# Flamingo block on one Trainium2 core: which weight quarters are split ahead of attention, and in which order the prelude loads its inputs

## The chip, the cores and the metric

The kernel runs on one core of one Trainium2 chip. TensorE (PE) does the matrix products, VectorE (DVE), ScalarE (ACT) and GpSimd (POOL) the rest, and SyncE (SP) issues most transfers; ACT and POOL issue transfers too. The metric is the device time of one execution in microseconds (us), the median of several runs.

## What is computed

```python
x = x + tanh(g_xattn) * attention(layernorm(x), ctx, Wq, Wk, Wv, Wo, bo)   # 4x512 tokens of 256; 64 context rows each; 16 heads of 64
x = x + tanh(g_ffn) * moe(layernorm(x), W1, b1, W2, b2, gate_W, shared_W, shared_b, gamma, beta)

# moe: top 2 of 8 experts per token, hidden 1024
combine = one-hot weights of the two largest softmax(flat @ gate_W), made to sum to 1
out = 0.5 * gelu(flat @ shared_W + shared_b)
for e in range(8):
    out = out + combine[:, e:e+1] * (gelu(flat @ W1[e] + b1[e]) @ W2[e] + b2[e])
out = layernorm(out) * gamma + beta
```

Everything enters and leaves in float32.

## The kernel before

The core walks through four stages: the prelude, attention (16 tiles of 128 tokens), the routing, and the mixture of experts (39 tiles).

**Prelude.** The attention weights are first combined with the context, in 45 groups `n` that go round the eight PSUM banks: n = 0 transposes the context, 1 to 4 (`KT0`) are the keys, 5 to 8 (`QT0`) transpose Wq, 9 to 24 (`A0`) make the score matrix of each head, 25 to 28 (`VT0`) are the values, and 29 to 44 (`VO0`) the products of values and Wo. TensorE fills a bank, and ACT or DVE empties it (`evac`); in the "split" groups, 9 to 24 and 29 to 44, both do, ACT first and DVE after it. Beside that DVE takes the row statistics of all 16 tiles of x for the first layer norm: tiles 0 to 7 between groups 4 and 8, tiles 8 to 15 one by one in groups 29 to 36, with the means after group 37. POOL turns the variances into `rstd` and `nmr` in two parts (`LN1_PARTS`). After group 44, ACT copies the high half of the first transposed tile (`xT_evac`), and DVE makes its low half (`xT_low`), once POOL has made `tgs`, the scale of the attention's output.

**Splitting the experts' weights.** The mixture multiplies in float16 with a high and a low half of each weight. The weights come in 32 quarters `q` of 512 KB, four for each expert, through two staging buffers (`stage`, the parity of q). Each goes through four steps: SP loads it, ACT writes the high half and scales the stage in place (`split_high`, two instructions), POOL writes the low half (`pool_low`, one instruction), and then SP may load quarter q + 2 into the same buffer. ACT takes a quarter in the prelude in every fourth group from n = 13 on (`SPLIT_FROM`); eight are taken so (`QUARTERS * EARLY`). POOL takes quarters 0 to 5 between the two parts of the layer norm (`LN1_AFTER = [0, 6]`), and 6 and 7 after the second.

**Attention.** Every engine runs `step` for i = 0 to 17, with three tiles in flight: scores and exponentials of tile i, transposed probabilities and output of tile i - 1, second layer norm and gate of tile i - 2. `step_quarters` says which quarters a step splits: two in steps 0 and 1 (8 to 11), one in each from step 2 on (10 + i). In ACT's step the order is: evacuation of the transposed probabilities of tile i - 1 (L672), normalised row i - 2 (L677), first exponential, two small evacuations, second exponential (L693), the quarters of the step (L290, L291), `ln1` of tile i + 2 (L602). DVE's low half of the probabilities (L878) waits for L672. In POOL's step the quarters stand behind the division of the probabilities (L492) and the rstd of tile i - 1. SP loads quarters 2 to 11 by `load`, and from 12 on in a loop, with the stores of a normalised row and of its transpose between two loads.

**Order of the transfers.** SP issues, in this order: context, Wk in two halves, Wq, x in four parts, quarters 0 and 1, Wv, Wo. ACT issues nine small ones at the start: two gates, gate_W, bo, gamma, beta, b1, shared_W, shared_b. The first six of these are waited for by the tanh of the gates, ahead of which ACT has group 7, and by POOL, which then makes `tgs` and scales bo, gamma and beta before its first quarter.

## Time and profile before

| | us |
|---|---|
| median of 3 runs | 530.38 |
| lowest and highest run | 529.75, 531.59 |
| profiled execution, its own time | 529.65 |
| its span, from the first to the last instruction | 527.9 |
| PE busy | 450.2 (85%) |
| DVE busy | 353.6 (67%) |
| ACT busy | 308.1 (58%) |
| POOL busy | 275.0 (52%) |

The span is what the trace covers; 1.75 us of the execution lie around it. The stages can be told apart in the trace by their lines: the prelude ends with the first score matmul (L1217) at 55.72 us, attention's steps follow up to about 180 us, and the mixture takes the second half and more. A row of the timeline has the start and the duration in us, then engine, line, operation, output and input, and the number of instructions merged into the row; in brackets stands how long the engine sat idle before it, and what released it.

### The profile page before, as it was taken

How to read it: one execution, taken by the hardware profiler on the slowest of the kernel's cores; microseconds unless marked ns; L12 is line 12 of the kernel's file. 1: busy time of each engine (PE TensorE's matmuls, PEld its weight loads, DVE VectorE, ACT ScalarE, POOL GpSimd, SP SyncE). 2: the span in 40 equal slices, each digit the busy share in tenths (PEclk: the TensorE clock that was granted, in tenths of full speed). 3: DMA queues.
4: the chain of work that ended last, by engine and by line, in shares of the span. 5: the costliest groups of instructions: out<-in, count | busy, mean ns of one | idle time of the engine just before them, and what ended most of it. 6: DMA issues, size and time to landing. Idle time of an engine off the chain costs nothing.

```text
span 527.9 us, 10790 instructions
## 1 busy us (share of the span) xinstructions
PE 450.2 (85%) x2672; PEld 288.2 (55%) x2673; DVE 353.6 (67%) x808; ACT 308.1 (58%) x697; POOL 275.0 (52%) x263
## 2 busy tenths in 40 slices
PE   4898689999999985799999999999999999998000
PEld 3777257676777753546555555555555555554000
DVE  0778689989999459625666666666666666666283
ACT  1699778877788655035555555555555555555040
POOL 4455689888899848303344333333333333432163
PEclk9999999999999998579999999999999999999555
DMA  6943243333233444041222222222222222232432
GB/s 248 371 142 120 80 149 108 104 121 103 92 115 110 124 137 160 20 130 32 40 42 40 40 40 40 40 40 40 40 39 41 39 41 39 39 47 24 133 115 83
DMA packets 35261, 46.26 MB, mean 88 GB/s; under 512 B 3297, under 2 KB 30754, under 8 KB 35106
## 3 DMA queue, kind: packets, MB, share of 16 engines
q1 hardware_dynamic: 26064, 33.82, 19.6%
q0 software_dynamic: 7536, 10.36, 12.2%
q10 hardware_dynamic: 1634, 1.75, 1.1%
q8 instruction: 13, 0.21, 0.2%
q14 instruction: 14, 0.11, 0.1%
HBM read 32.29 MB, written 11.53 MB: 83 GB/s over the span
## 4 chain that ended last, share of the span: by engine, by line
PE 54%; DVE 20%; DMA 7%; POOL 6%; issue 6%; ACT 5%; DVEq 0%; POOLq 0%; SPq 0%; ACTq 0%
PE PS L1350 18%; PE PS L1362 13%; PE PS L1340 7%; PE PS L1366 6%; DVE mx L865 3%; DVE rsum L889 2%; DVE AT L878 2%; DMA stage<-L_ffn_W 2%; PE PS L1198 2%; POOL WE L298 2%; PE PS L1135 2%; DMA acc_rows<-AT,sslot 2%; PE PS L1319 2%; DVE AT L982 2%; POOL AT L492 1%
## 5 line engine op out<-in xcount | busy, mean ns | idle before, releaser
L743 ACT ACTIVATE AT<-PS,b1T 128x128 f32<-128x128 f32 x312 | 88.5, 366 | 93.5 <-PE PS L1340 93.5
L1025 DVE SCALAR_TENSOR_TENSOR AT<-AT 128x512 f16<-128x512 f32 x78 | 54.1, 693 | 82.7 <-ACT AT L748 82.7
L1350 PE MATMUL PS<-WE,R 128*128 x468 | 109.2, 384 | 0.0
L567 POOL DMA_INDIRECT acc_rows<-AT,sslot x39 | 62.9, 1613 | 88.5 <-DVE AT L1053 88.5
L1362 PE MATMUL PS<-WE,AT 128*128 x312 | 103.7, 379 | 3.2 <-ACT AT L748 1.8
L1366 PE MATMUL PS<-WE,AT 128*128 x312 | 85.1, 273 | 0.4 <-DVE AT L1025 0.2
L546 POOL DMA_INDIRECT AT<-xn_rows,gslot x39 | 38.7, 993 | 89.0 <-DVE gslot L999 77.6
L298 POOL TENSOR_TENSOR WE<-stage,WE 128x1024 f16<-128x1024 f32 (+1 forms) x32 | 69.6, 2180 | 19.7 <-ACT stage L291 19.3
L1350 PEld LDWEIGHTS PS<-WE,R 128*128 128x128 f16 x468 | 46.2, 99 | 48.2 <-issue 2.7
L1036 DVE COPY AT<-PS 128x512 f32<-128x512 f32 x78 | 50.0, 682 | 6.2 <-PE PS L1350 5.8
L748 ACT ACTIVATE AT<-AT 128x512 f16<-128x512 f32 x78 | 49.1, 629 | 2.5
L1362 PEld LDWEIGHTS PS<-WE,AT 128*128 128x128 f16 x312 | 30.5, 98 | 34.0 <-issue 5.0
L1340 PE MATMUL PS<-ident,AT 128*128 128x128 f32 x312 | 42.2, 278 | 2.8 <-issue 2.5
L1340 PEld LDWEIGHTS PS<-ident,AT 128*128 128x128 f32 x312 | 33.8, 141 | 14.8 <-issue 13.4
L290 ACT ACTIVATE WE<-stage 128x1024 f16<-128x1024 f32 (+1 forms) x32 | 33.8, 1058 | 7.3 <-DMA stage<-L_ffn_W 7.2
L492 POOL TENSOR_TENSOR AT<-AT,rinv 128x512 f32<-128x512 f32 x32 | 32.7, 1044 | 8.7 <-DVE rinv L893 8.2
L1263 PE MATMUL PS<-WE,AT 128*128 (+1 forms) x128 | 34.9, 273 | 0.8 <-DVE AT L878 0.8
L1217 PE MATMUL PS<-WE,BUF 128*128 128x512 f16 (+1 forms) x128 | 32.8, 378 | 3.0 <-DVE WE L809 2.1
L1264 PE MATMUL PS<-WE,AT 128*128 (+1 forms) x128 | 34.9, 273 | 0.0
L1265 PE MATMUL PS<-WE,AT 128*128 (+1 forms) x128 | 34.9, 273 | 0.0
L1366 PEld LDWEIGHTS PS<-WE,AT 128*128 128x128 f16 x312 | 30.4, 98 | 7.8 <-DVE AT L1025 1.2
L291 ACT ACTIVATE stage<-stage 128x1024 f32<-128x1024 f32 x32 | 33.7, 1052 | 0.0
(172 smaller groups left out, 778.1 us busy)
## 6 DMA issues: line engine op xcount, KB each, us to landing
stage<-L_ffn_W SPq DMA_DIRECT2D x30, 512.0 KB, 3.6
X<-x SPq DMA_DIRECT2D x4, 512.0 KB, 12.8
xn_rows<-BUF SPq DMA_DIRECT2D x16, 128.0 KB, 1.7
XR<-BUF SPq DMA_DIRECT2D x16, 128.0 KB, 2.0
acc_rows<-XR SPq DMA_DIRECT2D x4, 512.0 KB, 3.6
AT<-acc_rows SPq DMA_DIRECT2D x4, 512.0 KB, 5.9
out<-X SPq DMA_DIRECT2D x4, 512.0 KB, 2.9
WE<-L_xattn_Wk SPq DMA_DIRECT2D x2, 512.0 KB, 6.9
```

Source lines behind the costliest of these rows:

```text
L298: pool.tensor_tensor(at(W16[:, :, 1, :], k), stage[:, s, :], at(W16[:, :, 0, :], k), ALU.subtract).then_inc(pool_lo, 1)
L492: pool.tensor_tensor(w, w, r, ALU.mult).then_inc(p_ready, 1)
L546: pool.indirect_dma_start(xs[:, u, :], None, xn2_dram, bass.IndirectOffsetOnAxis(ap=gcol[u], axis=0)).then_inc(ga[u], 16)
L567: pool.indirect_dma_start(acc_dram, bass.IndirectOffsetOnAxis(ap=scol[s], axis=0), ys[:, s, :], None, compute_op=ALU.add).then_inc(sc[s], 16)
L743: m = act.activation(g32[:, j, :], PS[:, 2 + h, P * (j % 4):P * (j % 4 + 1)], ACT.Gelu, bias=b1T[:, bass.ds(e * HC + j, 1)], scale=1 / W_S ...
L748: act.activation(g16[:, 0, 4 * h:4 * h + 4, :].rearrange("p j n -> p (j n)"), g32[:, 4 * h:4 * h + 4, :].rearrange("p j n -> p (j n)"), AC ...
L1025: dve.scalar_tensor_tensor(g16[:, 1, part, :].rearrange("p j n -> p (j n)"), g32[:, part, :].rearrange("p j n -> p (j n)"), H_SCALE, g16[: ...
L1036: dve.tensor_copy(h32[:, BANK * h:BANK * (h + 1)], PS[:, h, :]).then_inc(h_ready, 1)
L1340: m = pe.transpose(PS[:, 2 + h, P * j:P * (j + 1)], h32[:, c0:c0 + P], ident[:, :])
L1350: m = pe.matmul(PS[:, h, :], xsT16[:, a, c, :], wp, start=(n == 0 and a == HIGH), stop=(n == 3))
L1362: pe.matmul(PS[:, 4, :].rearrange("p (a n) -> p a n", a=2), g16[:, HIGH, j, :], w, start=(j == 0), stop=False, skip_group_check=True)
L1366: m = pe.matmul(PS[:, 4, 0:D], g16[:, LOW, j, :], w[:, 0, :], start=False, stop=(j == HC - 1), skip_group_check=True)
```

## The change

Six quarters instead of eight are split in the prelude, so that the steps 0 to 3 of attention take two quarters each (6 to 13); from step 4 on everything is as before. POOL takes quarters 0 to 4 ahead of the second part of the layer norm and quarter 5 behind it, and only then makes `tgs` and scales bo, gamma and beta. Wk is loaded in four quarters, each with a semaphore of its own, instead of two halves. Six of the nine small loads (bo, gamma, beta, b1, shared_W, shared_b) move from ACT's queue, at its start, to SP's, behind Wo and ahead of quarter 2. The tanh of the gates moves from behind group 7 to behind group 25.

```diff
@@ -37,8 +37,9 @@
 BANK = 512
 QUARTERS = 4
 QW = DC * HID * 2 // QUARTERS
-EARLY = 2
-SPLIT_LEAD = 2
+EARLY_Q = 6
+PEELED = 4
+LOOP_Q = 10
 W_SCALE = 256.0
 H_SCALE = 16.0
 A_SCALE = 64.0
@@ -187,7 +188,7 @@
         ld_x = [sem(f"ld_x{b}") for b in range(B)]
-        ld_wk = [sem(f"ld_wk{k}") for k in range(2)]
+        ld_wk = [sem(f"ld_wk{k}") for k in range(4)]
         ld_ctx, ld_wq, ld_wv, ld_wo, ld_small, ld_b2, ld_b1, ld_shared = [
             sem(n) for n in "ld_ctx ld_wq ld_wv ld_wo ld_small ld_b2 ld_b1 ld_shared".split()]
         ldq = [sem(f"ldq{s}") for s in range(2)]
@@ -305,11 +306,8 @@
         def step_quarters(i, g, u):
             if isinstance(i, int):
-                first = QUARTERS * EARLY
-                own = [first + 2 * i, first + 2 * i + 1] if i < 2 else []
-                return own + ([first + QUARTERS + i - SPLIT_LEAD] if i >= SPLIT_LEAD else [])
-            k = i + QUARTERS * (EARLY + 1) - SPLIT_LEAD
-            return [(g + (QUARTERS * (EARLY + 1) - SPLIT_LEAD) // 2 + 1, k)]
+                return [EARLY_Q + 2 * i, EARLY_Q + 2 * i + 1] if i < PEELED else [LOOP_Q + i]
+            return [(g + LOOP_Q // 2 + 1, i + LOOP_Q)]
@@ -333,7 +331,7 @@
             return sum(1 for m in range(n + 1) if not m % 2 or split_group(m))
         LN1_PARTS = [slice(0, 2 * TPB), slice(2 * TPB, TILES)]
-        LN1_AFTER = [0, 6]
+        LN1_AFTER = [0, 5]
         X_GROUP = GROUPS - 3
         SPLIT_FROM = GROUPS - 32
@@ -377,8 +375,8 @@
             sp.dma_start(ctx_sb[:, :, :], ctx_in.rearrange("b k d -> (b k) d").rearrange("(t p) d -> p t d", p=P)
                          ).then_inc(ld_ctx, 16)
-            for k in range(2):
-                part = slice(INNER // 2 * k, INNER // 2 * (k + 1))
+            for k in range(4):
+                part = slice(INNER // 4 * k, INNER // 4 * (k + 1))
                 sp.dma_start(Wk_sb[:, :, part], Wk[:, part].rearrange("(c p) n -> p c n", p=P)
                              ).then_inc(ld_wk[k], 16)
             sp.dma_start(Wq_sb, Wq.rearrange("(c p) n -> p c n", p=P)).then_inc(ld_wq, 16)
@@ -388,7 +386,13 @@
             load(1)
             sp.dma_start(Wv_sb, Wv.rearrange("(c p) n -> p c n", p=P)).then_inc(ld_wv, 16)
             sp.dma_start(Wo_sb, Wo.rearrange("(j p) n -> p j n", p=P)).then_inc(ld_wo, 16)
-            first = QUARTERS * (EARLY + 1)
+            sp.dma_start(bo_bc[:, :], bo.partition_broadcast(P)).then_inc(ld_small, 16)
+            sp.dma_start(tgam[:, :], gamma.partition_broadcast(P)).then_inc(ld_small, 16)
+            sp.dma_start(tbet[:, :], beta.partition_broadcast(P)).then_inc(ld_small, 16)
+            sp.dma_start(b1_rows[:, :], b1.rearrange("e (j p) -> (e j) p", p=P)).then_inc(ld_b1, 16)
+            sp.dma_start(sW[:, :, :], shared_W.rearrange("(c p) n -> p c n", p=P)).then_inc(ld_shared, 16)
+            sp.dma_start(sb_row[:, :], shared_b.rearrange("(a n) -> a n", a=1)).then_inc(ld_shared, 16)
+            first = QUARTERS * 3
             for q in range(2, first):
                 load(q)
@@ -396,7 +400,7 @@
             with sp.Fori(0, B) as b:
                 for v in range(QUARTERS):
                     wait(sp, pool_lo, 4 * b + (first + v - 1))
-                    sp.dma_start(stage_of(v % 2, v), quarter_of(b + (EARLY + 1), v)).then_inc(ldq[v % 2], 16)
+                    sp.dma_start(stage_of(v % 2, v), quarter_of(b + 3, v)).then_inc(ldq[v % 2], 16)
                     i = b * TPB + v
                     wait(sp, xn2_ready, i + 1)
                     sp.dma_start(at(xn2_rows, i), xn2_b[v % 2]).then_inc(st_xn2[v % 2], 16)
@@ -455,27 +459,27 @@
             pool.iota(pad_row[:, :], pattern=[[0, 1]], base=TOKENS + 1, channel_multiplier=1,
                       allow_small_or_imprecise_dtypes=True).then_inc(c_pool, 1)
+            pool.wait_ge(c_half, 1)
+            q = 0
+            for part, tiles in enumerate(LN1_PARTS):
+                while q < LN1_AFTER[part]:
+                    pool_low(pool, q, q % 2)
+                    q += 1
+
+                pool.wait_ge(ln1_mv, part + 1)
+                pool.tensor_tensor(rstd[:, tiles], nmr[:, tiles], mhalf[:, tiles], ALU.pow).then_inc(pchain, 1)
+                pool.wait_ge(pchain, 2 * part + 1)
+                pool.tensor_tensor(nmr[:, tiles], mv[:, tiles, 0], rstd[:, tiles], ALU.mult).then_inc(pchain, 1)
+                pool.wait_ge(pchain, 2 * part + 2)
+                pool.tensor_scalar(nmr[:, tiles], nmr[:, tiles], -1.0, None, ALU.mult).then_inc(ln1_ready, 1)
+            for q in range(LN1_AFTER[1], EARLY_Q):
+                pool_low(pool, q, q % 2)
             pool.wait_ge(tanh_ready, 1)
             pool.wait_ge(ld_small, 16 * 6)
             pool.tensor_scalar(tgs[:, :], tg[:, 0:1], 1 / (P_SCALE * VO_SCALE), None, ALU.mult).then_inc(tgs_ready, 1)
             pool.tensor_scalar(bo_bc[:, :], bo_bc[:, :], tg[:, 0:1], None, ALU.mult).then_inc(bo_ready, 1)
             pool.tensor_scalar(tgam[:, :], tgam[:, :], tg[:, 1:2], None, ALU.mult).then_inc(gb_ready, 1)
             pool.tensor_scalar(tbet[:, :], tbet[:, :], tg[:, 1:2], None, ALU.mult).then_inc(gb_ready, 1)
-            pool.wait_ge(c_half, 1)
-            q = 0
-            for part, tiles in enumerate(LN1_PARTS):
-                while q < LN1_AFTER[part]:
-                    pool_low(pool, q, q % 2)
-                    q += 1
-
-                pool.wait_ge(ln1_mv, part + 1)
-                pool.tensor_tensor(rstd[:, tiles], nmr[:, tiles], mhalf[:, tiles], ALU.pow).then_inc(pchain, 1)
-                pool.wait_ge(pchain, 2 * part + 1)
-                pool.tensor_tensor(nmr[:, tiles], mv[:, tiles, 0], rstd[:, tiles], ALU.mult).then_inc(pchain, 1)
-                pool.wait_ge(pchain, 2 * part + 2)
-                pool.tensor_scalar(nmr[:, tiles], nmr[:, tiles], -1.0, None, ALU.mult).then_inc(ln1_ready, 1)
-            for q in range(LN1_AFTER[1], QUARTERS * EARLY):
-                pool_low(pool, q, q % 2)
             pool.wait_ge(bo_ready, 1)
             pool.wait_ge(gb_ready, 2)
@@ -508,7 +512,7 @@
                                        ).then_inc(rstd2_ready, 1)
                 if not static or i != TILES:
                     for q in step_quarters(i, g, u):
-                        pool_low(pool, q, u if not static or i >= SPLIT_LEAD else q % 2)
+                        pool_low(pool, q, q % 2 if static else u)
                 if not static or i >= 2:
                     wait(pool, xn2_ready, i - 1)
                     pool.tensor_tensor(at(X, i - 2), at(X, i - 2), tbet[:, :], ALU.add).then_inc(x_beta, 1)
@@ -589,12 +593,6 @@
             act.dma_start(tg[:, 0:1], g_xattn.partition_broadcast(P)).then_inc(ld_small, 16)
             act.dma_start(tg[:, 1:2], g_ffn.partition_broadcast(P)).then_inc(ld_small, 16)
             act.dma_start(gW[:, :, :], gate_W.rearrange("(c p) n -> p c n", p=P)).then_inc(ld_small, 16)
-            act.dma_start(bo_bc[:, :], bo.partition_broadcast(P)).then_inc(ld_small, 16)
-            act.dma_start(tgam[:, :], gamma.partition_broadcast(P)).then_inc(ld_small, 16)
-            act.dma_start(tbet[:, :], beta.partition_broadcast(P)).then_inc(ld_small, 16)
-            act.dma_start(b1_rows[:, :], b1.rearrange("e (j p) -> (e j) p", p=P)).then_inc(ld_b1, 16)
-            act.dma_start(sW[:, :, :], shared_W.rearrange("(c p) n -> p c n", p=P)).then_inc(ld_shared, 16)
-            act.dma_start(sb_row[:, :], shared_b.rearrange("(a n) -> a n", a=1)).then_inc(ld_shared, 16)
             def ln1(i, s):
@@ -636,10 +634,10 @@
             for n in range(1, GROUPS):
                 if n % 2 or split_group(n):
                     evac(n)
-                if n == QT0 + 2:
+                if n == VT0:
                     act.wait_ge(ld_small, 16 * 6)
                     act.activation(tg[:, :], tg[:, :], ACT.Tanh).then_inc(tanh_ready, 1)
-                if n >= SPLIT_FROM and (n - SPLIT_FROM) % 4 == 0 and (n - SPLIT_FROM) // 4 < QUARTERS * EARLY:
+                if n >= SPLIT_FROM and (n - SPLIT_FROM) % 4 == 0 and (n - SPLIT_FROM) // 4 < EARLY_Q:
                     q = (n - SPLIT_FROM) // 4
                     split_high(act, q, q % 2)
                 if n == X_GROUP - 3:
@@ -694,7 +692,7 @@
                                    ).then_inc(exp_ready, 1)
                 if not static or i <= TILES:
                     for q in step_quarters(i, g, u):
-                        split_high(act, q, u if not static or i >= SPLIT_LEAD else q % 2)
+                        split_high(act, q, q % 2 if static else u)
                 if static and i + 2 == TPB:
                     act.wait_ge(ln1_ready, 2)
                 if not static or i + 2 < TILES:
@@ -1138,7 +1136,7 @@
             evacuated(pe, 0)
             for n in range(KT0, QT0):
-                pe.wait_ge(ld_wk[2 * (n - KT0) // (JC // 2)], 16)
+                pe.wait_ge(ld_wk[n - KT0], 16)
                 project(n, Wk_sb, 2 * (n - KT0))
             pe.wait_ge(ld_wq, 16)
             for n in range(QT0, A0):
```

## Rows read from the trace of the kernel before

**Rows 1.** Busy time by stretch: length, then PE, PEld, DVE, ACT, POOL with counts, clock, DMA.

```profile
40.00:50.00 10.00, 8.45 (x40) 7.09 (x38) 8.30 (x26) 10.00 (x17) 4.26 (x2) 1.00 0.48 147
```

**Rows 2.** Timeline of TensorE in the prelude.

```profile
7.90 9.59 PE L1135 MATMUL PS<-BUF,WE 128*128 128x256 f32 x32 [2.25 <-DMA WE<-L_xattn_Wk]
...
55.72 1.02 PE L1217 MATMUL PS<-WE,BUF 128*128 128x512 f16 x4 [2.09 <-DVE WE L809]
```

**Rows 3.** Timeline of VectorE in the prelude.

```profile
5.68 0.69 DVE L789 COPY BUF<-PS 128x512 f32<-128x512 f32 x1 [5.54 <-PE PS L1126]
...
43.80 0.67 DVE L809 SCALAR_TENSOR_TENSOR WE<-PS,WE 128x512 f16<-128x512 f32 x1
...
44.73 0.67 DVE L809 SCALAR_TENSOR_TENSOR WE<-PS,WE 128x512 f16<-128x512 f32 x1
...
49.83 0.17 DVE L827 TENSOR_SCALAR nmr<-mv 128x8 f32<-128x8 f32 x1
...
54.43 1.89 DVE L809 SCALAR_TENSOR_TENSOR WE<-PS,WE 128x512 f16<-128x512 f32 x3 [1.57 <-ACT WE L632]
...
56.23 0.41 DVE L851 TENSOR_TENSOR BUF<-PS,BUF 128x256 f16<-128x256 f32 x1
```

**Rows 4.** Timeline of ScalarE, end of the prelude.

```profile
46.98 1.11 ACT L290 ACTIVATE WE<-stage 128x1024 f16<-128x1024 f32 x1
47.94 1.09 ACT L291 ACTIVATE stage<-stage 128x1024 f32<-128x1024 f32 x1
...
55.10 0.47 ACT L608 ACTIVATE BUF<-PS 128x256 f16<-128x256 f32 x1
```

**Rows 5.** Timeline of GpSimd, prelude and steps 0 to 2.

```profile
19.62 0.26 POOL L460 TENSOR_SCALAR tgs<-tg 128x1 f32<-128x1 f32 x1 [12.43 <-ACT tg L641]
19.87 0.94 POOL L461 TENSOR_SCALAR bo_bc<-bo_bc,tg 128x256 f32<-128x256 f32 x1
...
50.07 1.66 POOL L472 TENSOR_TENSOR rstd<-nmr,mhalf 128x8 f32<-128x8 f32 x1 [2.68 <-DVE nmr L827]
...
52.31 4.22 POOL L298 TENSOR_TENSOR WE<-stage,WE 128x1024 f16<-128x1024 f32 x2
...
61.33 2.04 POOL L492 TENSOR_TENSOR AT<-AT,rinv 128x512 f32<-128x512 f32 x2 [4.11 <-DVE rinv L893]
...
72.74 4.22 POOL L298 TENSOR_TENSOR WE<-stage,WE 128x1024 f16<-128x1024 f32 x2
...
81.46 2.13 POOL L298 TENSOR_TENSOR WE<-stage,WE 128x1024 f16<-128x1024 f32 x1
```

**Rows 6.** Busy time by step, from its first score matmul to the next one's: steps 1, 2, 3, 5.

```profile
59.76:69.00 9.24, 6.88 (x47) 4.54 (x48) 6.88 (x14) 7.40 (x12) 6.91 (x5) 1.00 0.22 64
69.00:78.54 9.54, 7.77 (x55) 5.08 (x53) 7.48 (x17) 7.54 (x12) 8.38 (x9) 1.00 0.40 123
78.54:85.99 7.45, 7.12 (x55) 5.23 (x55) 6.82 (x15) 6.62 (x12) 6.56 (x9) 1.00 0.38 124
...
93.20:100.72 7.52, 7.26 (x54) 5.17 (x54) 6.82 (x15) 5.89 (x12) 6.61 (x9) 1.00 0.31 102
```

**Rows 7.** Timeline of ScalarE in attention, steps 2 and 4.

```profile
78.73 1.06 ACT L290 ACTIVATE WE<-stage 128x1024 f16<-128x1024 f32 x1 [1.17 <-DMA stage<-L_ffn_W]
...
88.01 1.09 ACT L672 ACTIVATE AT<-PS 128x512 f16<-128x512 f32 x2 [0.61 <-PE PS L1237]
```

**Rows 8.** Timeline of SyncE, which issues the transfers.

```profile
3.08 8.50 SPq L386 DMA_DIRECT2D X<-x  x4
...
15.21 0.71 SPq L390 DMA_DIRECT2D WE<-L_xattn_Wo  x1
27.34 38.52 SPq L376 DMA_DIRECT2D stage<-L_ffn_W  x9
```

**Rows 9.** Transfers of one kind, KB each, median us from issue to landing.

```profile
stage<-L_ffn_W SPq DMA_DIRECT2D x30, 512.0 KB, 3.6
...
BUF<-ctx SPq DMA_DIRECT2D x1, 256.0 KB, 3.6
```

More of the change, by code:

```diff
@@ L456, in _ @@
                       allow_small_or_imprecise_dtypes=True).then_inc(c_pool, 1)
-            pool.wait_ge(tanh_ready, 1)
-            pool.wait_ge(ld_small, 16 * 6)
-            pool.tensor_scalar(tgs[:, :], tg[:, 0:1], 1 / (P_SCALE * VO_SCALE), None, ALU.mult).then_inc(tgs_ready, 1)
-            pool.tensor_scalar(bo_bc[:, :], bo_bc[:, :], tg[:, 0:1], None, ALU.mult).then_inc(bo_ready, 1)
-            pool.tensor_scalar(tgam[:, :], tgam[:, :], tg[:, 1:2], None, ALU.mult).then_inc(gb_ready, 1)
-            pool.tensor_scalar(tbet[:, :], tbet[:, :], tg[:, 1:2], None, ALU.mult).then_inc(gb_ready, 1)
             pool.wait_ge(c_half, 1)
@@ L476, in _ @@
                 pool.tensor_scalar(nmr[:, tiles], nmr[:, tiles], -1.0, None, ALU.mult).then_inc(ln1_ready, 1)
-            for q in range(LN1_AFTER[1], QUARTERS * EARLY):
+            for q in range(LN1_AFTER[1], EARLY_Q):
                 pool_low(pool, q, q % 2)
+            pool.wait_ge(tanh_ready, 1)
+            pool.wait_ge(ld_small, 16 * 6)
+            pool.tensor_scalar(tgs[:, :], tg[:, 0:1], 1 / (P_SCALE * VO_SCALE), None, ALU.mult).then_inc(tgs_ready, 1)
+            pool.tensor_scalar(bo_bc[:, :], bo_bc[:, :], tg[:, 0:1], None, ALU.mult).then_inc(bo_ready, 1)
+            pool.tensor_scalar(tgam[:, :], tgam[:, :], tg[:, 1:2], None, ALU.mult).then_inc(gb_ready, 1)
+            pool.tensor_scalar(tbet[:, :], tbet[:, :], tg[:, 1:2], None, ALU.mult).then_inc(gb_ready, 1)
             pool.wait_ge(bo_ready, 1)
```

## The prediction, made before the changed kernel ran

> **What bounds the kernel now.** I read the page's busy shares first: no engine is full over the span, so what the change is worth is read from its own two stretches. The second view is the busy time by stretch: late in the prelude ACT works 10.00 of 10 us, while DVE has 8.30 [rows 1]. The timelines say the same: ACT runs without a gap up to `xT_evac`, which ends at 55.57 [rows 4], and the first score matmul follows at 55.72 [rows 2]; DVE stood 1.57 us idle for ACT just before [rows 3]. So ACT sets the end of the prelude, and the two quarters that the change takes out of it are on that path. At the very start the path is another one: TensorE waits 2.25 us for the first half of Wk, starts at 7.90 [rows 2], and DVE and ACT follow its key groups.
>
> The third view is the busy time by step of attention. Steps 1 and 2, as TensorE's first score matmuls delimit them, last 9.24 and 9.54 us, step 3 lasts 7.45 and step 5 7.52 [rows 6]. A quarter split in ACT's step i stands ahead of the evacuation of the probabilities of tile i, so it stretches TensorE's step i + 1: the two long ones are those behind the double splits of steps 0 and 1. In the short ones TensorE is busy for 7.12 to 7.26 us, which is nearly all of them. A step with one quarter is bound by TensorE and DVE, one with two by the splits.
>
> The sums are in times of the profiled execution: 529.65 us, of which 527.9 are span. It lies 0.73 us under the median of the runs, 530.38. A measurement of this kernel can tell about 0.3% from no change, 1.6 us.
>
> **The end of the prelude: a gain of 1.5 us.** A quarter costs ACT two instructions that begin 0.96 and 0.95 us apart [rows 4], 1.9 us, so two give 3.8 us of ACT: `xT_evac` would end near 51.8. But step 0 needs `xT_low` too, which DVE starts at 56.23 [rows 3] behind its own groups and behind `tgs`. What is late next is worked out on those two.
> DVE, groups 30 to 36: evacuation and statistics take 0.93 us a group (from 43.80 to 44.73) [rows 3] and ACT held them up for little more than 0.1 us in all, so the means come at 49.9 instead of 50.00 [rows 3]. Seven groups at 0.60 us follow without a wait: 54.1.
> POOL: the second part of the layer norm takes 2.24 us (50.07 to 52.31), from 49.95 on to 52.2; quarter 5, now behind it, 2.11 (half of 4.22) to 54.3; `tgs` 0.26 [rows 5] to 54.6. DVE begins `xT_low` at 54.7 instead of 56.23: a gain of 1.5 us. Bounds: 1.1 if quarter 5 or `tgs` comes a little late, 2.1 if only DVE's groups counted.
> The other three scalings on POOL, 0.93 us each as the one in [rows 5], used to stand in 12.43 us of idle time. Now they run from 54.6 to 57.4, and the addition of bo after them ends near 58.2. POOL's next work, the first division, was at 61.33 after 4.11 us of idle time [rows 5] and will be at 59.8, so they cost nothing; the cover is 1.6 us.
> The tanh, 25 groups late instead of 7, has its six loads behind Wo. It is not waited for before `tgs`, some 20 us later: nothing. Quarter 7 is loaded when the low half of 5 is written, 54.3, and lands at 57.9 by the 3.6 us of [rows 9], before ACT wants it in step 0 near 61: nothing.
>
> **The start: a gain of 0.4 us.** DVE has the transposed context at 6.37 (5.68 and 0.69) [rows 3], TensorE starts at 7.90, so an earlier first piece of Wk can give at most 1.5 us. It may give nothing: the context, 256 KB, took 3.6 us to land, as long as the median 512 KB quarter [rows 9], so that half the bytes bought no time there. I take 0.4, nearer to that row. All of the prelude behind it hangs on these key groups and moves along. The trace does not show how the first transfers share the path, so both ends stay in the range.
> The Trainium skill (DMA: Bandwidth & Descriptors, "Anatomy of one DMA") fits a transfer with 2.0 us and its bytes at 436 GB/s, which would bring 256 KB 0.6 us before 512 KB, an estimate; the sum would be 0.2 us better by it, and the equal 3.6 us of this trace speak against it.
> The six small loads give the engines that move data to Wq, x and quarters 0 and 1 earlier. No work waits for those by this trace, so nothing.
>
> **Steps 2 and 3: a loss of 3.8 us.** Both now take two quarters. By the periods: the steps behind double splits lasted 9.24 and 9.54, the one behind a single 7.45, so 1.79 + 2.09 = 3.9 us [rows 6]. By a replay in times of before: in step 2 ACT takes the first quarter at 78.73, waiting 1.17 us for its load [rows 7], as quarter 12 did, and ends at 80.6. The second is loaded when POOL ends the low half of the quarter two before it, 72.74 + 4.22 = 76.96 [rows 5], and lands at 80.5, so it follows at once, to 82.5: all that is behind it in ACT is 1.9 us late. In step 3 the exponential is 1.9 late too; its first quarter is loaded at 83.6, when POOL's low half of [rows 5] ends, and lands at 87.2, its second at 85.7 and 89.3. ACT ends the second at 91.2, `ln1` at 91.75, where L672 began at 88.01 after waiting 0.61 us for TensorE [rows 7]: 3.7 us late. Steady steps catch nothing up, as TensorE fills them. I take 3.8. Bounds: 3.0, if half of ACT's wait for TensorE at L672 absorbs some in both steps and the loads come early; 4.6, if POOL, which has two more low halves of 2.13 us each, is the later one.
> The stores of the normalised rows now stand behind quarter 12's load in SP's queue, which waits for step 2's low half, which is one step later than now; their buffers are written again two steps after they are filled: nothing. From step 4 on order and count are as before, and the routing and the mixture only move.
>
> **The sum.** 3.8 - 1.5 - 0.4 = +1.9 us: 531.5 for a profiled execution, 532.3 for the median, 0.36% slower. Its own range, with the three terms from 3.3 to 4.3, 1.2 to 2.0 and 0 to 0.8: 530.9 to 533.5.
>
> **The rivals.**
> The second quarters are hidden (not slower). ACT is busy for 5.89 of the 7.52 us of a steady step [rows 6], so 1.6 us are idle in each, and the prelude's 1.9 stay. If all is absorbed: 528.5; if 0.4 us a step are left, 529.3. For it: the idle time is nearly a quarter's 1.9. Against it: it lies ahead of the exponentials, not where the split stands, and steps 1 and 2 lost their 2 us each. It decides from under 0.95 us a step. Chance 0.13.
> The start gives its whole 1.5 us, as TensorE starts at 6.4 and everything moves: 3.8 - 1.5 - 1.5 = +0.8, 531.2. With the prelude's upper bound of 2.1 it is 530.6. For it: the wait of 2.25 us is real, and smaller first pieces are what it waits for. Against it: the context's 3.6 us. Chance 0.2.
> SP is late with quarter 2. SP issued the four parts of x in 8.50 us, 2.1 each, but Wo in 0.71 [rows 8]. Wo was out at 15.92; two more pieces of Wk make that 17.3 at most. Six small loads at 0.71 end at 21.6, ahead of quarter 2's issue at 26.9 (27.34 less the start's 0.4) [rows 8]; at 2.1 they end at 30.1. Quarter 2 would be 3.1 us late, ACT, which has no gap there, would stand for it, and the result is +5.0: 535.4. It decides from 1.6 us an issue. Against it: the slow issues fell in the time in which ACT issued too, and it no longer does. Chance 0.1.
> The Trainium skill (Trainium Kernel Development and Optimization, "Key Constraints") says that transfers issued by several engines share the same 16 and interleave, so that a second issuer saves only issue time; by that the move to SP takes this saving back, which is the last rival's mechanism, and no more.
> The change as a whole does nothing, since gains and losses cancel: 530.4, chance 0.05.
>
> **How the numbers follow.** The forecast has 0.52 and gives the time, 532.3. Slower by over 0.3% is above 532.0: about 0.4 of the forecast's 0.52 when its range is cut there and the last rival's 0.1, 0.5. Faster is under 528.8: most of the first rival and little else, 0.1. The rest, 0.4, is within. The range leaves out the last rival and the better half of the first: 529.1 to 534.2.
>
> **What would show it.** Right: the first score matmul near 53.8; the key groups from 7.5 on; `xT_low` directly behind `tgs`; TensorE's steps 3 and 4 at 9.3 us, two more long ones behind the first two; step 5's first score matmul (93.20 before) near 95.1, and every later stage as long as before. Wrong: steps 3 and 4 at 7.5 to 8; a wait of ACT for quarter 2's load of more than 0.5 us; the tanh or POOL's scalings holding up `tgs`; a clock of TensorE in routing or mixture that differs, for which nothing in the change gives a reason.

## The result: slower by half a per cent

| | us |
|---|---|
| before, median of 20 runs | 529.79 (526.96 to 532.07) |
| changed, median of 20 runs | 532.82 (529.70 to 536.13) |
| ratio, with its 95% interval | 1.0051 [1.0030, 1.0071] |
| profiled execution of the changed kernel, its span | 532.70, 530.8 |

The forecast was 532.3, slower. The changed kernel is 3.0 us slower where 1.9 were forecast. On the pages VectorE, ScalarE and GpSimd are as busy as before, to within 0.5 us. TensorE is busy for 461.8 us where before had 450.2, and its granted clock differs in two places above all: eights in slices 7 and 8 (80 to 106 us), and 8 and 5 in slices 15 and 16 (186 to 212 us, in the routing), where before had nines and then 9 and 8. Here is the line of the changed kernel, and behind it that of the kernel before:

```profile
PEclk9999998899999985579999999999999999999655
```

```profile
PEclk9999999999999998579999999999999999999555
```

The routing did not become longer by it: from step 7's first score matmul to the first matmul of the mixture the kernels take 119.5 and 119.6 us. What follows is about the first place.

**The start of the changed kernel.** TensorE's timeline, to be held against [rows 2]:

```profile
7.16 9.15 PE L1133 MATMUL PS<-BUF,WE 128*128 128x256 f32 x32 [1.53 <-DMA WE<-L_xattn_Wk]
...
52.28 1.02 PE L1215 MATMUL PS<-WE,BUF 128*128 128x512 f16 x4 [1.05 <-ACT BUF L606]
54.06 0.60 PE L1219 MATMUL PS<-WE,BUF 128*128 128x512 f16 x2 [0.76 <-DVE BUF L849]
```

The key groups begin at 7.16 instead of 7.90, and their 32 matmuls take 9.15 us instead of 9.59. The first score matmul comes at 52.28 instead of 55.72, but the third part of the score waits for DVE until 54.06. DVE's timeline shows what for, against [rows 3]:

```profile
48.72 0.17 DVE L825 TENSOR_SCALAR nmr<-mv 128x8 f32<-128x8 f32 x1
48.80 4.27 DVE L807 SCALAR_TENSOR_TENSOR WE<-PS,WE 128x512 f16<-128x512 f32 x7
53.58 0.42 DVE L849 TENSOR_TENSOR BUF<-PS,BUF 128x256 f16<-128x256 f32 x1 [0.51 <-POOL tgs L479]
54.70 0.69 DVE L863 TENSOR_REDUCE mx<-PS 128x8 f32<-128x512 f32 x1 [0.70 <-PE PS L1219]
```

DVE's last seven groups run without a gap, in one row of 4.27 us, and then `xT_low` (L849) waits 0.51 us for `tgs` and runs at 53.58, 2.65 us ahead of the 56.23 of [rows 3]. GpSimd's timeline, against [rows 5], has the order that makes it so:

```profile
48.97 1.67 POOL L470 TENSOR_TENSOR rstd<-nmr,mhalf 128x8 f32<-128x8 f32 x1 [6.51 <-DVE nmr L825]
...
51.22 2.13 POOL L299 TENSOR_TENSOR WE<-stage,WE 128x1024 f16<-128x1024 f32 x1
53.31 0.24 POOL L479 TENSOR_SCALAR tgs<-tg 128x1 f32<-128x1 f32 x1
...
58.68 2.05 POOL L496 TENSOR_TENSOR AT<-AT,rinv 128x512 f32<-128x512 f32 x2 [1.53 <-DVE rinv L891]
```

The second part of the layer norm, quarter 5, `tgs`, and after the other scalings 1.53 us of idle time are left in front of the first division, so those scalings cost nothing.

**Its steps 1 to 6** (busy time from one step's first score matmul to the next's, columns as in [rows 1], with TensorE's granted clock third from the end):

```profile
57.11:66.35 9.24, 6.88 (x46) 4.54 (x47) 6.88 (x14) 7.47 (x12) 6.95 (x6) 1.00 0.23 65
66.35:75.84 9.49, 7.76 (x55) 5.07 (x53) 7.47 (x17) 7.62 (x13) 8.40 (x9) 1.00 0.34 111
75.84:86.78 10.94, 9.02 (x55) 6.02 (x55) 7.26 (x17) 9.20 (x14) 10.31 (x11) 0.84 0.53 151
86.78:97.45 10.67, 9.03 (x54) 5.94 (x54) 6.80 (x15) 8.26 (x14) 8.63 (x9) 0.84 0.49 160
97.45:104.58 7.13, 7.10 (x55) 5.26 (x54) 6.42 (x13) 4.24 (x9) 4.86 (x7) 1.00 0.13 42
104.58:112.16 7.58, 7.31 (x55) 5.24 (x55) 6.93 (x15) 5.99 (x12) 6.74 (x9) 1.00 0.39 115
```

Steps 1 and 2 are as long as before [rows 6]. Steps 3 and 4 have become 10.94 and 10.67 us, and they alone have a clock of 0.84. At the start of step 3 the changed kernel is 2.70 us ahead (75.84 against 78.54), at that of step 7 it is 3.94 behind (112.16 against 108.22 in the timeline of before): these four steps lost 6.6 us. From there to the first matmul of the mixture the distance stays (231.7 against 227.7 us), and from there to the end of the span the profiled execution gets 1.1 us back (530.8 against 527.9), which the section on the hardware takes up.

TensorE's timeline shows the clock inside step 3, in the output matmuls (L1261 to L1263, 24 of them, all 256 columns):

```profile
81.85 0.44 PE L1251 MATMUL PS<-ident,BUF 128*128 128x128 f32 x2 [1.01 <-ACT BUF L675]
82.12 0.27 PE L1261 MATMUL PS<-WE,AT 128*128 128x256 f16 x1
...
82.78 0.29 PE L1261 MATMUL PS<-WE,AT 128*128 128x256 f16 x1
82.89 0.39 PE L1262 MATMUL PS<-WE,AT 128*128 128x256 f16 x1
83.07 0.42 PE L1263 MATMUL PS<-WE,AT 128*128 128x256 f16 x1
...
86.27 0.30 PE L1263 MATMUL PS<-WE,AT 128*128 128x256 f16 x1
86.41 0.51 PE L1272 MATMUL PS<-gW,BUF 128*128 128x8 f32 x4
```

They begin 0.11 us apart, at the higher of the two levels, 2.4 GHz, and from 82.9 to 86.2 us 0.21 apart, at 1.2 GHz. The group takes 4.29 us (82.12 to 86.41), where in a step without a drop it takes 2.62. The same happens from 93.2 to 96.5. Each drop makes its group 1.67 us longer, 3.3 in all. How much of that the steps pay for is another question, as they also wait for other engines.

### The profile page after: what moved, and what is told of

It reads as the page before. It is cut to its first block, busy times and chain, and to the rows that moved or that the text cites. A ratio compares the mean times of both kernels' runs of the same rounds, so it can differ in the third digit from the quotient of the medians.

```text
span 530.8 us, 10792 instructions
## 1 busy us (share of the span) xinstructions
PE 461.8 (87%) x2672; PEld 294.6 (55%) x2673; DVE 353.6 (67%) x808; ACT 308.6 (58%) x697; POOL 275.1 (52%) x263
## 4 chain that ended last, share of the span: by engine, by line
PE 58%; DVE 14%; issue 5%; POOL 4%; DMA 3%; ACT 3%; DVEq 0%; POOLq 0%; ACTq 0%
PE PS L1348 18%; PE PS L1360 13%; PE PS L1338 7%; PE PS L1364 6%; PE PS L1196 4%; PE PS L1194 3%; DVE mx L863 2%; DVE rsum L887 2%; DVE AT L876 2%; PE PS L1317 2%; POOL WE L299 1%; POOL AT L496 1%; DVE AT L866 1%; PE PS L1261 1%; PE PS L1262 1%
## 5 line engine op out<-in xcount | busy, mean ns | idle before, releaser
L1348 PE MATMUL PS<-WE,R 128*128 x468 | 108.1, 381 | 0.0
L1338 PEld LDWEIGHTS PS<-ident,AT 128*128 128x128 f32 x312 | 33.8, 141 | 14.9 <-issue 13.7
L1261 PE MATMUL PS<-WE,AT 128*128 (+1 forms) x128 | 36.5, 285 | 0.8 <-DVE AT L876 0.8
L1262 PE MATMUL PS<-WE,AT 128*128 (+1 forms) x128 | 36.5, 285 | 0.0
L1263 PE MATMUL PS<-WE,AT 128*128 (+1 forms) x128 | 36.4, 285 | 0.0
```

The costliest lines, as they stand in the source:

```text
L1261: pe.matmul(O_ps, PT16[:, v, HIGH, j, :], high, start=(j == 0), stop=False)
L1262: pe.matmul(O_ps, PT16[:, v, LOW, j, :], high, start=False, stop=False)
L1338: m = pe.transpose(PS[:, 2 + h, P * j:P * (j + 1)], h32[:, c0:c0 + P], ident[:, :])
L1348: m = pe.matmul(PS[:, h, :], xsT16[:, a, c, :], wp, start=(n == 0 and a == HIGH), stop=(n == 3))
```

## The experiments

"Ratio" is that of the kernel to the kernel before, timed beside it, with its 95% interval.

| run | quarters ahead | median us | ratio |
|---|---|---|---|
| changed kernel, again | 6 | 532.60 | 1.0042 [1.0014, 1.0070] |
| new loads alone | 8 | 529.02 | 0.9971 [0.9946, 0.9996] |
| six quarters alone | 6 | 532.53 | 1.0032 [1.0008, 1.0055] |
| Wk pieces alone | 8 | 529.11 | 0.9984 [0.9959, 1.0009] |
| kept busy in steps 2, 3 | 6 | 533.34 | 1.0054 [1.0029, 1.0079] |
| stores apart | 6 | 530.64 | 1.0003 [0.9975, 1.0031] |
| stores apart, again | 6 | 530.26 | 1.0006 [0.9975, 1.0037] |
| new loads, early scalings | 8 | 529.21 | 0.9983 [0.9959, 1.0008] |
| the same with seven | 7 | 531.60 | 1.0042 [1.0015, 1.0069] |
| the same, kept busy ahead of step 0 | 8 | 529.44 | 1.0006 [0.9981, 1.0031] |
| stores apart, early scalings | 6 | 531.52 | 1.0042 [1.0020, 1.0064] |

How long steps 1 to 6 lasted in the profiles, worked out from the starts of the first score matmul of each step in TensorE's timeline; a star marks a step with a drop of the clock:

| run | 1 | 2 | 3 | 4 | 5 | 6 | sum |
|---|---|---|---|---|---|---|---|
| before | 9.24 | 9.54 | 7.45 | 7.21 | 7.52 | 7.50 | 48.5 |
| before, second profile | 9.24 | 9.40 | 7.63 | 7.25 | 7.46 | 7.51 | 48.5 |
| changed | 9.24 | 9.49 | 10.94* | 10.67* | 7.13 | 7.58 | 55.1 |
| changed, again | 9.24 | 9.26 | 9.61 | 10.21 | 7.44 | 7.49 | 53.3 |
| six quarters alone | 9.24 | 9.78 | 8.88 | 12.75* | 7.11 | 7.60 | 55.4 |
| kept busy | 9.24 | 9.86 | 9.37 | 9.99 | 7.45 | 7.48 | 53.4 |
| stores apart | 9.24 | 9.13 | 10.22 | 8.64 | 7.48 | 7.55 | 52.3 |
| stores apart, again | 9.24 | 9.15 | 11.63* | 7.44 | 8.06 | 7.54 | 53.1 |
| stores apart, early scalings | 9.24 | 11.51* | 7.42 | 10.95 | 7.42 | 7.51 | 54.1 |
| new loads alone | 9.67 | 9.50 | 7.59 | 7.21 | 7.53 | 7.47 | 49.0 |

**The changed kernel a second time**, with no edit.

> The changed kernel once more, for a second profile. Its first one is 2.9 us longer than the profile of before: 2.65 us gained up to the first maximum of step 0, about 3.6 lost by the two more double splits, and 3.3 lost because TensorE's granted clock halved twice, for 3.3 us each, in the output matmuls of tiles 2 and 3. Theory A (the four double steps in a row bring these drops on every time): both drops are there again, steps 3 and 4 last 10.7 to 10.9 us, the time is 2.5 to 3.5 us over before. Theory B (the drops are chance of one execution): steps 3 and 4 last about 9.2 us, and the time in other executions comes from elsewhere.

Theory B. The second profile has no drop in prelude and attention (its steps are in the second table), so the drops do not come every time. The median of the kernel is as high as ever, 1.0042. Steps 1 to 6 are 1.8 us shorter together than with the two drops (53.3 against 55.1), and this profiled execution, 530.97 us, lies 1.6 below the median of its runs, so drops may still have a share in the median; the other executions have no profile to tell. Without drops steps 3 and 4 are not 9.2 us each, as Theory B had it, but 9.61 and 10.21. Between the start of step 3 (76.11, 2.43 ahead) and that of step 7 (110.86, 2.64 behind) it loses 5.1 us. ScalarE's timeline of this profile shows what is longer than the forecast's replay:

```profile
76.17 1.06 ACT L291 ACTIVATE WE<-stage 128x1024 f16<-128x1024 f32 x1 [1.04 <-DMA stage<-L_ffn_W]
...
78.46 1.06 ACT L291 ACTIVATE WE<-stage 128x1024 f16<-128x1024 f32 x1 [0.28 <-DMA stage<-L_ffn_W]
...
85.09 1.06 ACT L291 ACTIVATE WE<-stage 128x1024 f16<-128x1024 f32 x1 [0.35 <-DMA stage<-L_ffn_W]
...
88.55 1.06 ACT L291 ACTIVATE WE<-stage 128x1024 f16<-128x1024 f32 x1 [1.46 <-DMA stage<-L_ffn_W]
```

The two quarters of step 2 wait 1.04 and 0.28 us for their loads, those of step 3 0.35 and 1.46. The last is quarter 13. Its load is issued at 83.46:

```profile
81.36 0.36 SPq L403 DMA_DIRECT2D stage<-L_ffn_W  x1
82.00 0.38 SPq L406 DMA_DIRECT2D xn_rows<-BUF  x1
82.54 0.55 SPq L408 DMA_DIRECT2D XR<-BUF  x1
83.46 0.36 SPq L403 DMA_DIRECT2D stage<-L_ffn_W  x1
84.07 0.36 SPq L406 DMA_DIRECT2D xn_rows<-BUF  x1
84.58 0.49 SPq L408 DMA_DIRECT2D XR<-BUF  x1
```

It is there 5.1 us later, when ScalarE begins, where the load of quarter 12, issued at 81.36, took 3.7, and the median load 3.6 [rows 9]. Two loads of 512 KB and four stores of 128 KB are issued within 3.7 us there, as the step's two low halves are done one behind the other and the rows of two tiles have become ready.

**The new order of the transfers alone.**

```diff
-EARLY_Q = 6
-PEELED = 4
+EARLY_Q = 8
+PEELED = 2
...
-        LN1_AFTER = [0, 5]
+        LN1_AFTER = [0, 6]
```

> The changed kernel with eight quarters ahead of attention again: only the order of the transfers, the Wk pieces, the tanh and GpSimd's later scalings are changed from before. Theory A (the loss is all from the two double steps and what they do to the clock): steps 3 and 4 last 7.3 to 7.5 us again without a drop of the clock; the start gives 1.2 us, and tgs behind quarter 7 on GpSimd takes some 0.3 of it, so 528.5 to 529.5 where before has 529.8: 0.1 to 0.3% faster. Rival (the new order of transfers costs something later): same or slower than before.

0.9971 [0.9946, 0.9996], the only interval of the whole study that lies below one. Steps 3 and 4 are 7.59 and 7.21 again. The new order costs nothing later; Theory A holds. `tgs` held DVE up by 0.45 us, and the clock dropped in this profile too, as step 0 began (from 54.9 us), ahead of the steps of the table.

**Six quarters alone**, on the kernel before.

```diff
-EARLY = 2
-SPLIT_LEAD = 2
+EARLY_Q = 6
+PEELED = 4
+LOOP_Q = 10
...
-        LN1_AFTER = [0, 6]
+        LN1_AFTER = [0, 5]
```

> The kernel before with six quarters ahead of attention and nothing else changed. Theory A: the prelude ends 1.5 to 2.1 us earlier, two more steps of 9.2 us cost 3.6, and if the clock drops as in the changed kernel 3.3 more: +1.5 to +2.1 us without the drops, +4.8 to +5.4 with them. Rival (the loss comes from the loads' new order): not slower than before by more than 1.5 us.

1.0032 [1.0008, 1.0055], +1.7 us by the ratio, as Theory A without the drops says; +2.7 by the medians. The quarters alone make the loss. The profile has one drop all the same, in step 4, which lasts 12.75 us. DVE's timeline has `xT_low` without a wait for `tgs`, which GpSimd makes early here, and the first maximum of step 0 2.9 us ahead of the 57.35 of before:

```profile
53.38 0.41 DVE L849 TENSOR_TENSOR BUF<-PS,BUF 128x256 f16<-128x256 f32 x1
54.49 0.69 DVE L863 TENSOR_REDUCE mx<-PS 128x8 f32<-128x512 f32 x1 [0.70 <-PE PS L1219]
```

The score-matrix groups of this profile began 0.45 us ahead of before's by chance (below; 18.71 against 19.16 us in TensorE's timelines), which leaves 2.4 us for the two quarters: somewhat beyond the 2.1 that the forecast gave for the case that only DVE's groups count. (The last kernel with six quarters has no wait for `tgs` either, and comes to 2.0 by the same reckoning: 54.67 and 18.45 us.) Quarter 13 waits 1.56 us for its load, as in the changed kernel.

The two halves do not add up. By their ratios the loads give 0.3% and the quarters cost 0.3%, and together they should be about even; together they measured 0.42 and 0.51% slower. By the medians the halves give +1.9 us and the whole +2.8 and +3.0. With intervals of 0.2 to 0.3% to each side of every ratio this can be chance; whether the two act on each other is open.

**Wk in four pieces alone**, on the kernel before.

```diff
-        ld_wk = [sem(f"ld_wk{k}") for k in range(2)]
+        ld_wk = [sem(f"ld_wk{k}") for k in range(4)]
...
-            for k in range(2):
-                part = slice(INNER // 2 * k, INNER // 2 * (k + 1))
+            for k in range(4):
+                part = slice(INNER // 4 * k, INNER // 4 * (k + 1))
...
-                pe.wait_ge(ld_wk[2 * (n - KT0) // (JC // 2)], 16)
+                pe.wait_ge(ld_wk[n - KT0], 16)
```

> The kernel before with Wk in four pieces and nothing else changed. Theory A (the pieces make the start, the small loads do nothing for it): TensorE's first key matmul at 7.0 to 7.4 us instead of 7.90, the time 0.5 to 1 us below before. Rival (the first piece lands early only because the small loads are out of the way): 7.7 to 7.9 us, no gain.

```profile
6.80 5.48 PE L1135 MATMUL PS<-BUF,WE 128*128 128x256 f32 x14 [1.18 <-DMA WE<-L_xattn_Wk]
```

TensorE starts at 6.80. The pieces alone make the earlier start; moving the small loads is not needed for it. The time, 0.9984 [0.9959, 1.0009], is 0.5 us lower by the medians and not distinguishable from none.

**TensorE kept busy in steps 2 and 3.** Ten matmuls of 512 columns are added in each of the two steps and written to a PSUM bank that nobody reads; the output is unchanged.

```diff
+            def busy(n, u):
+                for _ in range(n):
+                    pe.matmul(PS[:, 7, :], xnT16[u][:, HIGH, 0, :], at(A16[:, :, 0, HIGH, 0:BANK], 0),
+                              start=True, stop=True)
...
...
+                if static and i in (2, 3):
+                    busy(6, u)
                 if not static or i + 1 < TILES:
                     transpose_x(i + 1, v)
+                if static and i in (2, 3):
+                    busy(4, u)
```

> The changed kernel with ten matmuls of 512 columns more in each of the steps 2 and 3 on TensorE, written to a PSUM bank that nobody reads, six ahead of the transposition of the normalised x and four behind it, where TensorE stood idle in steps 3 and 4 of the profile. Theory A (the clock drops because TensorE stood idle just before): no drop, the output matmuls of tiles 2 and 3 start 0.11 us apart throughout, and the time is 1.5 to 3.3 us below the changed kernel's; if the matmuls come ahead of idle time that is elsewhere, at worst one of the drops stays. Rival (the drops hang on the load of the chip or on power, not on idle time): drops as before or longer, and the time is that of the changed kernel or up to 2 us more.

No drop in this profile, but there was none in the changed kernel's second profile either. The time, 1.0054, is the changed kernel's: Theory A's 1.5 to 3.3 us did not come, and the rival's time is the measured one, though without the rival's drops. Steps 3 and 4 are 9.37 and 9.99 long, with 1.46 us of wait for quarter 13: they still wait for ScalarE and its loads. Whether fewer drops were paid for by the twenty matmuls themselves (step 2 lasts 9.86 us where it was 9.26 and 9.49) is not shown; this profiled execution too, 531.71 us, lies 1.6 below the median.

**The stores kept apart from the loads.** In the first pass of SyncE's loop the two stores of row 0 go ahead of quarter 12's load, and quarter 13's load directly behind it.

```diff
...
+            store_loop(0, 0)
+            load_loop(0, 0)
+            load_loop(0, 1)
+            store_loop(0, 1)
+            for v in range(2, QUARTERS):
+                load_loop(0, v)
+                store_loop(0, v)
+            with sp.Fori(1, B) as b:
...
-            with sp.Fori(0, B) as b:
```

> The changed kernel with the first pass of SyncE's loop written out in another order: the two stores of row 0 ahead of quarter 12's load, and quarter 13's load directly behind 12's. Theory A (step 4 lasts 9.9 to 10.2 us, not 9.2, because quarter 13's load takes 5.0 us instead of 3.6 with the four stores beside it, so that ScalarE waits 1.4 us for it): the load takes 3.6 to 4.0 us, ScalarE waits under 0.5 us, and the time is about 1 us below the changed kernel's. Rival (two loads of 512 KB in a row slow each other): the wait stays above 1.2 us and so does the time.

```profile
87.79 1.06 ACT L291 ACTIVATE WE<-stage 128x1024 f16<-128x1024 f32 x1 [0.35 <-DMA stage<-L_ffn_W]
```

ScalarE waits 0.35 us for quarter 13 instead of 1.46, after a load of 4.3 us instead of 5.1. Theory A, though 4.3 is beyond its 4.0: the load of quarter 12 directly ahead may account for the rest. The two stores now go out at 75.61 and 76.16 in SyncE's timeline, beside the load of quarter 11, and for that ScalarE waits 0.71 us instead of 0.28. The time is 2.2 us below the changed kernel's, 1.0003 [0.9975, 1.0031]. Since that was twice what Theory A gave it, the same kernel ran once more:

> The changed kernel with the stores of row 0 ahead of quarter 12's load, once more, since the kernel with the same order and the early scalings came out at +0.42% where this one had +0.03%. If the order is worth 1 us, this is 530.3 to 531.5, 0.1 to 0.3% over before; if the first result was luck of the sessions, 532 and more, 0.4 to 0.5% over before, as the changed kernel.

530.26, 1.0006 [0.9975, 1.0037], a little better than the first expectation and far from the second. The order of the queue is worth about 0.4% in both sessions. The profiles account for 1.0 us of it: steps 1 to 6 last 52.3 against 53.3 us where no clock dropped; the second profile has a drop in step 3 and 53.1. That drop cost little, as step 4 then lasted 7.44 only: the two together take 19.07 us with it and 18.86 without. Where the rest comes from is open.

**Eight quarters with GpSimd's scalings in its idle time** behind quarters 4 and 5.

```diff
                 while q < LN1_AFTER[part]:
                     pool_low(pool, q, q % 2)
                     q += 1
+                    if q == 5:
+                        pool.wait_ge(tanh_ready, 1)
+                        pool.wait_ge(ld_small, 16 * 6)
...
+                    if q == 6:
...
```

The scalings of `tgs` and bo now stand behind quarter 4, those of gamma and beta behind quarter 5.

> Eight quarters ahead of attention, the new order of the transfers, and GpSimd's four scalings of tgs, bo, gamma and beta moved into its idle time behind quarters 4 and 5. Theory A (with eight quarters and the scalings at the end, DVE's xT_low came 0.45 us late for tgs): first maximum of step 0 at 56.2 to 56.7 us (57.35 before), steps as before, the time 0.8 to 1.2 us below before, the fastest of all here. Rival (ScalarE, which has the same quarters, sets the end whatever GpSimd does): no faster than with the scalings at the end, 529.0.

```profile
53.78 1.89 DVE L809 SCALAR_TENSOR_TENSOR WE<-PS,WE 128x512 f16<-128x512 f32 x3 [1.58 <-ACT WE L632]
55.59 0.41 DVE L851 TENSOR_TENSOR BUF<-PS,BUF 128x256 f16<-128x256 f32 x1
```

The time is the rival's: 529.21 against 529.02. The profile is less clear. `xT_low` no longer waits for `tgs`, and what is left ahead of it is DVE's wait of 1.58 us for ScalarE, which was there with the late scalings too. It runs at 55.59, where it ran at 55.67 with them, but the score-matrix groups of this profile began 0.51 us later (18.10 against 17.59), so that against its own start it is some 0.6 us earlier. A gain of that size, 0.1%, is below what the medians can tell.

**The same with seven quarters.**

> As the kernel with eight quarters and early scalings, with seven quarters ahead of attention: one double step more. Theory A (a quarter taken from the prelude is worth at most the 1.9 us of ScalarE as long as ScalarE sets the end, and a double step costs 1.8 to 2.1): within 0.5 us of that kernel. Rival (the double steps cost more the more there are, through late loads or drops of the clock): 1 us or more above it.

Rival: 531.60, 2.4 us above. In the profile the third double step cost far more than its 1.8 to 2.1: TensorE's step 3 lasts 12.06 us, with waits of 1.29 and 0.81 us for the loads of step 2 in ScalarE's timeline and a drop of the clock inside it.

**Eight quarters, TensorE kept busy ahead of step 0**, by nine matmuls into a bank that the scores overwrite; the output is unchanged.

```diff
             evacuated(pe, 8 * (GROUPS // 8) + 1)
             pe.wait_ge(ld_small, 16 * 6)
+            for _ in range(9):
+                pe.matmul(PS[:, 1, :], at(A16[:, :, 0, HIGH, 0:P], 0), at(A16[:, :, 0, HIGH, 0:BANK], 0),
+                          start=True, stop=True)
```

> The kernel with eight quarters, the new order of transfers and early scalings, with nine matmuls of 512 columns more on TensorE in its idle time ahead of step 0, written to a bank that the first scores overwrite. Theory A (in three kernels with eight quarters the clock halved for 3.3 us as TensorE took up work at step 0 after 2 us of idle time, which held the first maximum up by 0.4 to 0.7 us and step 1 by more): no drop at 54 to 59 us, the step 1 starts at 59.0 instead of 60.2, and the time is 0.5 to 1.5 us below the kernel without these matmuls. Rival (such a drop comes anyway, later): a drop in another place and the same time.

```profile
53.07 2.11 PE L1204 MATMUL PS<-WE 128*128 128x512 f16 x9
55.23 1.04 PE L1220 MATMUL PS<-WE,BUF 128*128 128x512 f16 x4
```

The idle time is filled, the profile has no drop, and step 1 starts at 59.35 where it was 60.21. The time did not follow: 529.44, 1.0006. Inconclusive: one profile shows the gain that was expected, twelve runs do not.

**Six quarters with both repairs**, the stores apart and the scalings early. One thing more is different: `LN1_AFTER = [0, 6]` puts quarter 5's low half ahead of the second part of the layer norm.

> Six quarters with both repairs: the two stores of row 0 ahead of quarter 12's load as in the run with the stores apart, quarter 5 ahead of the second part of the layer norm and GpSimd's scalings in its idle time. Theory A (DVE waited 0.51 us for tgs): 0.5 us below the run with the stores apart, 0 to 0.2% faster than before. Rival (the gain ahead of attention is lost in steps 1 to 4 again, whose splits wait for loads): the same as that run.

Neither: 531.52, 1.0042, worse than the stores apart alone. Its prelude ends no earlier (first maximum at 54.67). In ScalarE's timeline quarter 13 waits 1.21 us for its load again and quarter 12 1.32, though quarter 13's load takes 4.5 us, about as in the other two kernels with the stores apart (4.3 and 4.5), and not the 5.1 of the unrepaired order. The clock dropped in step 2, which lasts 11.51 us.

So the repair of the queue gained in the kernel in which it was tried twice, and with another timing ahead of it the load is shorter but the time is not. Why is open.

**The kernel before, a second profile.**

> The kernel before, for a second profile. The first had no drop of TensorE's clock in prelude and attention, while six of the ten profiles of the other kernels have one or two of 3.3 us each. If the drops come with the kernels, there is none here; if they come by chance with any of them, there may be one. Steps 1 and 2 last 9.2 to 9.7 us, steps 3 to 5 7.2 to 7.6.

Its time was 529.35. (The expectation miscounts: six of nine profiles of the other kernels had drops by then.) There is one drop, at the end of the prelude, in the 12 matmuls that took 2.75 us in the first profile, whose row stands first here:

```profile
50.88 2.75 PE L1183 MATMUL PS<-WE,XR 128*128 128x256 f32 x12
```

```profile
51.13 0.41 PE L1171 MATMUL PS<-ident,BUF 128*128 128x128 f32 x2 [2.14 <-DVE WE L809]
51.38 4.44 PE L1183 MATMUL PS<-WE,XR 128*128 128x256 f32 x12
```

So the drops do not come only with the change; the kernel before has them too. Their place goes with the number of quarters, though. Of the six profiles with eight quarters four have a drop, all between 51 and 59 us, at the end of the prelude or in step 0; of the eight with six or seven quarters five have one or two, all in steps 2 to 4. Steps 1 to 5 are as expected but for step 3, 7.63 where 7.6 was the upper end.

## Why the prediction was right

**What bounds.** Both readings held: ScalarE at the end of the prelude (with eight quarters DVE stood 1.57 and 1.58 us idle for it whether the scalings were late or early), the splits in double steps.

**The end of the prelude, forecast 1.5 us.** The first maximum of step 0 came 2.65 us earlier (54.70 against 57.35), of which 1.18 were there when DVE evacuated the last key group (16.34 against 17.52). The remaining 1.47 is the term, and `xT_low` stood behind `tgs` as the replay had it. By the same measure the four other profiles of this prelude give 1.0 to 1.7. With `tgs` out of the way it was 2.4 and 2.0, around the upper bound of 2.1.

**The start, forecast 0.4 us, range to 1.5.** Mis-sized. TensorE starts at 7.00 to 7.42 us in the ten profiles with the new order, against 7.90 to 7.99 in the three with Wk in halves, 0.5 to 1.0 earlier, and 1.1 earlier with the pieces alone. The row of the context, on which the forecast leaned, did not carry over to Wk. The forecast also cited the Trainium skill (DMA: Bandwidth & Descriptors, "Anatomy of one DMA"), whose fit was measured on transfers that GpSimd issues, while SyncE issues these. The 0.6 us estimated from it lies within what the profiles show. The rest of the 1.18 was chance: the same 32 matmuls took 9.15 and 9.69 us in two profiles of the changed kernel and 9.59 in the one before.

**Steps 2 and 3, forecast 3.8 us, range to 4.6.** The mechanism was right and in its place: steps 3 and 4 of TensorE, and no other. The size was 5.1 us in the profile without a drop. The failing part of the replay is the sentence that lands quarter 13 by the median load's 3.6 us: it took 5.1, with quarter 12's load and four stores beside it, and ScalarE waited 1.46 us. The forecast saw that the stores now stand behind quarter 12's load and asked only whether their buffers are free in time, not what they do to the load beside them.

**The signs.** `xT_low` directly behind `tgs` came, and so did the two more long steps behind the first two. Others missed with the sizes: the first score matmul was expected near 53.8 and came at 52.28 and 52.78, the key groups at 7.5 and came at 7.16 and 7.35, steps 3 and 4 at 9.3 us and lasted 9.61 and 10.21 without drops. Step 5's first score matmul was expected near 95.1 and came at 97.45 and 95.93. One sign of being wrong came too: in the 48 us ahead of the mixture, the routing, TensorE's clock was 0.62 where before had 0.79. But over all fourteen profiles it is 0.62 to 0.79 there, in kernels with eight quarters too, and the stage was as long as before.

**The sum, forecast +1.9 us.** In the second profile it is 5.07 lost less the 2.43 by which step 3 began earlier, +2.64 at step 7, and the medians give +3.0 and, in the second session, +2.75 (532.60 against 529.85). The two wrong sizes, the start too small and the steps too small, are of opposite signs in the sum, so that it came nearer than its terms is partly luck. What share of the 3.0 the drops of the clock have, for which the forecast had no term, is not shown.

**The rivals.** Hidden second quarters: excluded. Steps 3 and 4 together last 18.4 to 21.6 us in the seven profiles with six quarters, where before had 14.7 and 14.9. Of the single double steps only two are shorter than 8.6 us, 7.42 and 7.44, each directly behind a step with a drop. A late quarter 2: SyncE did need 5.37 us for the first small load, which the timeline shows, and 1.4 us for one on average, not far from the 1.6 at which the rival decides. But Wo was out at 14.03, earlier than the forecast had it, SyncE was through with all six at 22.5, and quarter 2's load went out at 26.20:

```profile
13.56 0.47 SPq L388 DMA_DIRECT2D WE<-L_xattn_Wo  x1
14.08 5.37 SPq L389 DMA_DIRECT2D bo_bc<-L_xattn_bo  x1
...
26.20 48.53 SPq L374 DMA_DIRECT2D stage<-L_ffn_W  x10
```

ScalarE waited 0.47 us for quarter 2, within the 0.5 allowed. The start's whole 1.5 us did not come in the changed kernel.

## What to carry to other kernels

Work that is spread over steps is only moved to where it is free if the step's own chain has room at the place where it stands; a step's idle time elsewhere is worth nothing. Price a load in a step that issues more than one by the transfers beside it, not by the median of the single ones, and look at which stores a later wait in the same queue pushes on top of it. Before a difference is explained by an event of one profile, look at a second profile of the same kernel: here the most striking event, two drops of the clock that made the output groups 3.3 us longer, was in one profile of two, and the loss was there without it.
